# Edge weights, scans and a decay factor kept in PSUM, and a new order of VectorE's steps, in a graph-attention kernel on one Trainium2 core

## The chip, the cores and the metric

One NeuronCore of one Trainium2 chip runs the whole program in one launch. The metric is the device time of one execution in microseconds (us); the kernel before is given as the median of three timed executions.

## The reference, cut to what matters

A graph block with three layers of typed edge attention, then a linear attention, then a mixture of experts. 6250 nodes, 100000 edges sorted by their target, 256 features in 8 heads of 32. The change lies wholly in this part of each layer:

```python
scores = jnp.sum(q_dst * kt, axis=-1) / scale          # edge x head
scores = scores * mu[l].T[edge_type]
m = jax.ops.segment_max(scores, dst, num_segments=N)
e = jnp.exp(scores - m[dst])
s = jax.ops.segment_sum(e, dst, num_segments=N)
w = e / (s[dst] + 1e-10)
agg = jax.ops.segment_sum(V[src] * w[..., None], dst, num_segments=N)
```

## The kernel before, in words

Each layer has an edge stage (`build_edges`), a stage that builds the table of keys and values by source node and edge type, and a tail (projection, norms, feed-forward). The edge stage takes the edges in 832 visits of 128 edges against one block of 128 target nodes each. A step (`n`) is four visits, so 208 steps a layer and 624 in all; a round (`c`) is four steps, or 16 visits, after which one softmax maximum is carried on. The sums of a step run seven steps behind its products with the keys (LAG = 7, `old = n - LAG`), and the rows of ten steps lie in a ring in SBUF (RING = 10).

What each engine does in a step, in the order of its own queue, which is written out by hand:

- GpSimd issues four indirect DMAs (L733), each of which gathers 128 rows (key and value, 2 KB each) into the ring. It waits only for the ring: for the second gather matmul of ten steps before.
- TensorE: the first half of `gather_up` for step `old` (L832, L835, L836: the weighted values of two visits are brought to their nodes; it waits for "picked" of ScalarE and "weighed" of VectorE), half of `expand` for step `n + 1` (L818: queries to edges), the second half of `gather_up`, the second half of `expand`, and then one small matmul of the softmax's chain, another in each step of the round: `turn_scores` (L843, waits for the round's last reduce), `to_heads` (L849, waits for `spread_ends`), `turn_most` (L863, waits for `join_back`), `spread_gap` (L867, waits for the diagonal). `to_visits` (L856) stands right behind the first gather of the step after `to_heads`.
- VectorE: `add` of the step before (L926), `multiply` (L903: expanded queries in PSUM times keys in the ring), `add`, `reduce` (L909: sums by head), and as the last thing `weigh` for `old + 1` (L916: values in the ring times the edges' weights, which lie in the ring's last 8 columns). Between them stand the round's small steps: `scan_tiles` and `scan_back` (L943, L948) and `spread_ends` (L956) in the first step, `chain` (L967 to L970), `mask_heads` (L976), `enter_visits` (L982), `join`, `join_back` and `measure_gap` (L988, L993, L1005) in the second, `subtract` (L998) and `make_diag` (L1012) in the third, `rescale` (L934, L936) in the fourth.
- ScalarE: `carry` (L770: the other sum from PSUM to the table), `exponents` once a round (L780: exp of `less` into the ring), `measure_rows` (L757, four) and `choose` (L765) for the gather's selection matrix, a second `carry`, then `measure` and `choose_t` (L744, L750) for the expansion's.

PSUM: banks 0 to 3 take the expanded queries, A_BANK = 4 and 5 the first sum of each pair of visits (columns 0 to 263), B_BANK = 6 the second, MISC = 7 all small matmuls of the chain. The scans' results (`both`), the maximum (`most`), the weights and the decay lie in SBUF.

## Time and profile before

| | us |
|---|---|
| median of three timed executions | 7185.98 (7176.56 to 7204.36) |
| the profiled execution | 7182.54 |
| its span, first to last instruction | 7181.0 |
| TensorE busy, share of the span | 6204.1 (86%) |
| VectorE busy | 4778.0 (67%) |
| ScalarE busy | 3499.2 (49%) |
| GpSimd busy | 3013.3 (42%) |
| first and last L733, first layer | 353.9 and 1504.8 |
| the same, second layer | 2197.2 and 3346.9 |
| the same, third layer | 4040.6 and 5189.9 |

Engines in the rows: PE is TensorE's matmul, PEld its weight load, DVE VectorE, ACT ScalarE, POOL GpSimd. The shares are means over the span, in which the three edge stages alternate with stages of quite other limits; so the edge stages have to be read by themselves. "Idle before" is the time that an engine rested before an instruction, with what released it; "issue" is a rest in which it waited for nothing that the profile shows. A VectorE instruction's record overlaps the start of the next one a little, so what an instruction takes of the engine is read from start to start.

### The profile page before, as it was taken

The numbers are of one execution on the slowest core, as the hardware profiler recorded it, in microseconds if no ns is written. First come the engines' busy times: TensorE is split into PE (matmuls) and PEld (weight loads), VectorE is DVE, ScalarE is ACT, GpSimd is POOL, SyncE is SP. The second block draws the span as 40 slices with busy tenths as digits, with TensorE's granted clock in tenths as the row PEclk, the third lists the DMA queues.
The fourth block names the chain that finished last, engine by engine and source line by source line (L and its number), as shares of the span: only waits on it lengthen the run. The fifth ranks groups of instructions, "written<-read, shape, count | busy, mean of one in ns | idle before, by whom it ended". The sixth has DMA issues, their size and how long they took to land. (4 is left out here: it accounts for less than half of the span.)

```text
span 7181.0 us, 97031 instructions
## 1 busy us (share of the span) xinstructions
PE 6204.1 (86%) x25396; PEld 4188.4 (58%) x25396; DVE 4778.0 (67%) x9039; ACT 3499.2 (49%) x7980; POOL 3013.3 (42%) x3027
## 2 busy tenths in 40 slices
PE   0888998989978899988997889999989756999999
PEld 0855555556676555555666655655556423666666
DVE  4588998965556899987454688999845584232223
ACT  0567777742245777775223577777622211222223
POOL 1177777730015777775001477777700131000000
PEclk9999999989988999998998999999999997999999
DMA  5777777730057777774003877777600201000000
GB/s 147 257 241 216 219 218 217 220 93 32 29 194 253 215 220 222 220 216 144 29 29 122 277 212 217 221 220 222 199 24 32 70 26 24 23 23 23 23 23 18
DMA packets 603202, 1010.75 MB, mean 141 GB/s; under 512 B 113687, under 2 KB 436723, under 8 KB 602835
## 3 DMA queue, kind: packets, MB, share of 16 engines
q0 software_dynamic: 207120, 674.60, 30.9%
q1 hardware_dynamic: 379107, 318.02, 14.9%
q10 hardware_dynamic: 16608, 13.97, 0.6%
q8 instruction: 141, 2.31, 0.1%
q14 instruction: 226, 1.85, 0.1%
HBM read 847.70 MB, written 158.62 MB: 140 GB/s over the span
## 5 line engine op out<-in xcount | busy, mean ns | idle before, releaser
L733 POOL DMA_INDIRECT arena<-scratch_rows,idx_key x2496 | 2680.0, 1074 | 829.7 <-issue 750.9
L818 PE MATMUL psum<-table,arena 128*128 x4992 | 1357.3, 397 | 81.0 <-ACT arena L750 63.5
L818 PEld LDWEIGHTS psum<-table,arena 128*128 128x128 f32 x4992 | 970.9, 198 | 246.1 <-issue 91.2
L832 PE MATMUL psum<-arena 128*128 128x264 f32 x2496 | 840.7, 420 | 266.3 <-issue 249.5
L381 POOL TENSOR_TENSOR arena<-arena 128x4 f32<-128x4 f32 x117 | 24.0, 205 | 2355.8 <-DVE arena L353 2355.8
L903 DVE TENSOR_TENSOR arena<-psum,arena 128x1024 f32<-128x1024 f32 x624 | 756.1, 1212 | 290.2 <-DMA arena<-scratch_rows,idx_key 260.9
L770 ACT COPY table<-psum 128x264 f32 x1248 | 464.4, 372 | 949.9 <-PE psum L836 948.8
L836 PE MATMUL psum<-arena 128*128 128x264 f32 x2496 | 921.2, 452 | 0.0
L757 ACT ACTIVATE arena<-iota_row,keycol 128x128 bf16<-128x128 f32 x2496 | 794.8, 392 | 0.0
L916 DVE TENSOR_TENSOR arena<-arena 128x1024 f32<-128x1024 f32 x624 | 756.9, 1213 | 0.3
L909 DVE TENSOR_REDUCE arena<-arena 128x32 f32<-128x1024 f32 x624 | 752.3, 1206 | 0.5
L1641 PE MATMUL psum<-arena 128*128 128x512 f32 (+1 forms) x1664 | 697.1, 570 | 1.1 <-ACT arena L1134 1.1
L1724 ACT ACTIVATE arena<-psum,arena 128x512 f32<-128x512 f32 (+1 forms) x416 | 291.5, 751 | 803.5 <-PE psum L1641 803.0
L832 PEld LDWEIGHTS psum<-arena 128*128 128x128 f32 x2496 | 441.2, 197 | 412.3 <-issue 352.8
L926 DVE SCALAR_TENSOR_TENSOR table<-table,started,psum 128x264 f32 x1248 | 599.4, 480 | 82.2 <-PE psum L836 54.4
L1832 DVE SCALAR_TENSOR_TENSOR table<-psum,arena,table 128x256 f32<-128x256 f32 x416 | 172.5, 477 | 601.9 <-PE psum L1709 601.8
L1269 PE MATMUL psum<-arena,tail 128*128 128x512 f32 (+1 forms) x1248 | 529.7, 577 | 43.1 <-ACT arena L1134 43.0
L1285 PE MATMUL psum<-tail,arena 128*128 128x256 f32 x2352 | 514.6, 379 | 1.4 <-ACT arena L1314 1.4
L1641 PEld LDWEIGHTS psum<-arena 128*128 128x128 f32 x1664 | 307.3, 191 | 325.6 <-issue 318.1
L744 ACT ACTIVATE arena<-arena,minus_col 128x512 bf16<-128x512 bf16 x624 | 450.2, 721 | 86.1 <-DMA arena<-scratch_keyrow 86.1
L1134 ACT COPY arena<-psum 128x1024 f32<-128x1024 f32 x104 | 105.2, 1011 | 777.7 <-PE psum L1123 777.7
L1285 PEld LDWEIGHTS psum<-tail,arena 128*128 128x128 f32 x2352 | 446.4, 190 | 63.3 <-ACT arena L1314 2.9
(208 smaller groups left out, 8223.2 us busy)
## 6 DMA issues: line engine op xcount, KB each, us to landing
scratch_rows<-arena SPq DMA_DIRECT2D x294, 384.0 KB, 3.0
arena<-scratch_keyrow SPq DMA_DIRECT2D x624, 128.0 KB, 4.1
arena<-scratch_rows,idx_key POOLq DMA_INDIRECT x2496, 4.2
arena<-scratch_state SPq DMA_DIRECT2D x52, 512.0 KB, 3.8
scratch_state<-arena SPq DMA_DIRECT2D x39, 512.0 KB, 2.9
arena<-scratch_state POOLq DMA_DIRECT2D x147, 128.0 KB, 3.2
arena<-scratch_masks SPq DMA_DIRECT2D x156, 96.0 KB
arena<-in_x SPq DMA_DIRECT2D x1, 6656.0 KB, 21.6
```

Of the source, the lines that this page charges most:

```text
L733: pool.indirect_dma_start(out=slots(n)[:, q, 0:KV], out_offset=None, in_=dram.rows, in_offset=bass.IndirectOffsetOnAxis(ap=k.idx_key[:, m: ...
L757: ins = act.activation(apart[:, q, :], k.iota_row[:, :], ACT.Abs, scale=-1.0, bias=k.keycol[:, 4 * n + q:4 * n + q + 1])
L818: t = pe.matmul(k.psum[:, 2 * (n % 2) + q // 2, (q % 2) * D:(q % 2 + 1) * D], pick_t[n % 2][:, q, :], k.queries[:, ds(blocks[q], 1), :].re ...
L832: pe.matmul(k.psum[:, A_BANK + pair, 0:RW], pick[n % 2][:, 2 * pair, :], rows[:, 0], start=True, stop=True)
L836: pe.matmul(k.psum[:, ds(bank, 1), 0:RW].rearrange("p a n -> p (a n)"), pick[n % 2][:, 2 * pair + 1, :], rows[:, 1], start=False, stop=Tru ...
L903: dve.tensor_tensor(keys(n), k.psum[:, b:b + 2, :].rearrange("p b (q d) -> p (b q) d", d=D), keys(n), ALU.mult).then_inc(s["multiplied"], 1)
L909: dve.tensor_reduce(scores[n // 4 % 2][:, at:at + 4 * H].rearrange("p (q h) -> p q h", h=H), keys(n).rearrange("p q (h d) -> p q h d", h=H ...
L916: dve.tensor_tensor(rows, rows, along(slots(n)[:, :, KV:KV + H], 3, HD), ALU.mult).then_inc(s["weighed"], 1)
L926: dve.scalar_tensor_tensor(row, row, k.started[:, p:p + 1], k.psum[:, A_BANK + p % 2, 0:RW], ALU.mult, ALU.add).then_inc(s["added"], 1)
L1269: t = pe.matmul(k.psum[:, 6 + j % 2, 0:nodes], w1[:, f, j * P:(j + 1) * P], unitT[:, f, 0:nodes], start=(f == 0), stop=(f == 1))
L1285: t = pe.matmul(two_banks(k, 4)[:, q, :], hidden[:, j, q * P:(q + 1) * P], w2[:, j, :], start=(j == 0), stop=(j == J - 1))
L1641: t = pe.matmul(k.psum[:, bank + f2, 0:nodes], wts[:, 2 * e + f, f2 * P:(f2 + 1) * P], of[:, f, 0:nodes], start=(f == 0), stop=(f == 1))
```

## The change

The exponents are written by ScalarE first to 128 columns of PSUM bank 4, behind the sum (`weights`), and then a second time into the ring as before (for the sum of the weights); a new semaphore "written" marks the second. `weigh` reads the weights from PSUM. Both scans, the maximum's first half (`join`) and the decay factor are written to and read from the MISC bank; `most` in SBUF is only the final maximum. `less` has a place of its own. The decay and the weights become the first operand of their products. On ScalarE, `measure_rows` moves ahead of `exponents`. On VectorE, `subtract` and `make_diag` move behind the step's second add, and `weigh` moves ahead of `reduce` in three of four steps, so that `reduce` (and behind it the round's small steps) ends the step; in the step that needs a new round's weights, `weigh` stays last.

```diff
-    both, most = a.take([2 * P]), a.take([P])
-    less = both[:, 0:P]
+    less, most = a.take([P]), a.take([P])
...
+    weights = k.psum[:, A_BANK, RW:RW + P]
+
+    def misc(at, count):
+        return k.psum[:, MISC, at:at + count]
...
             def exponents(c):
                 act.wait_ge(s["less"], c + 1)
+                act.activation(weights, less, ACT.Exp, scale=-1.0).then_inc(s["weights"], 1)
...
-                ins.then_inc(s["weights"], 1)
+                ins.then_inc(s["written"], 1)
...
-                act.activation(decay, k.psum[:, MISC, factor_at:factor_at + H], ACT.Exp, scale=-1.0).then_inc(s["decay"], 1)
+                act.activation(misc(decay_at, H), misc(factor_at, H), ACT.Exp, scale=-1.0).then_inc(s["decay"], 1)
...
+                if 0 <= old + 1 < NQ:
+                    measure_rows(old + 1)
                 if n >= 6 and (n - 6) % 4 == 0 and (n - 6) // 4 < VK:
                     exponents((n - 6) // 4)
                 if 0 <= old + 1 < NQ:
-                    measure_rows(old + 1)
                     choose(old + 1)
...
                     pe.wait_ge(s["weighed"], n + 1)
+                    if n % 4 == 0:
+                        pe.wait_ge(s["written"], n // 4 + 1)
...
-                dve.tensor_tensor(rows, rows, along(slots(n)[:, :, KV:KV + H], 3, HD), ALU.mult).then_inc(s["weighed"], 1)
+                by = weights[:, 4 * at * H:4 * (at + 1) * H].rearrange("p (q h) -> p q h", h=H)
+                dve.tensor_tensor(rows, along(by, 3, HD), rows, ALU.mult).then_inc(s["weighed"], 1)
...
-                dve.tensor_tensor(row, row, along(decay, 2, HD), ALU.mult)
+                dve.tensor_tensor(row, along(misc(decay_at, H), 2, HD), row, ALU.mult)
...
-                if c:
-                    dve.wait_ge(s["weights"], c)
-                dve.tensor_tensor_scan(both[:, 0:P], masks[c % 3][:, 0, :], k.psum[:, MISC, turned_at:turned_at + P], -BIG,
+                dve.tensor_tensor_scan(misc(turned_at, P), masks[c % 3][:, 0, :], misc(turned_at, P), -BIG,
                                        ALU.add, ALU.max).then_inc(s["scanned"], 1)
...
-                if has and at == 2:
-                    subtract(c)
                 if n < NQ:
                     multiply(n)
...
                     add(2 * old, blocks[0])
+                if has and at == 2:
+                    subtract(c)
                 if has and at == 0:
                     scan_back(c)
                 if has and at == 1:
                     enter_visits(c)
+                if has and at == 2 and c:
+                    make_diag(c)
+                if 0 <= old + 1 < NQ and (old + 1) % 4:
+                    weigh(old + 1)
                 if n < NQ:
                     reduce(n)
...
-                if 0 <= old + 1 < NQ:
+                if 0 <= old + 1 < NQ and (old + 1) % 4 == 0:
                     weigh(old + 1)
```

## Rows read from the trace of the kernel before

**Rows 1.** The page, part 5; columns: instruction, count; busy us, mean ns; idle before, releasers.
```profile
L733 POOL DMA_INDIRECT arena<-scratch_rows,idx_key x2496 | 2680.0, 1074 | 829.7 <-issue 750.9
...
L903 DVE TENSOR_TENSOR arena<-psum,arena 128x1024 f32<-128x1024 f32 x624 | 756.1, 1212 | 290.2 <-DMA arena<-scratch_rows,idx_key 260.9
```
**Rows 2.** Source view of L903, first layer's edge stage: count, duration ns min/median/max, first and last start.
```profile
L903 DVE TENSOR_TENSOR arena<-psum,arena x208: 1190/1216/1226, 366.4 to 1508.9; 128x1024 f32<-128x1024 f32 x104
```
**Rows 3.** Timeline of all engines, 909 to 913 us; columns: start, duration, engine, instruction, [idle before].
```profile
909.95 1.20 DVE L916 TENSOR_TENSOR arena<-arena 128x1024 f32<-128x1024 f32 x1
...
910.15 1.82 POOL L733 DMA_INDIRECT arena<-scratch_rows,idx_key  x1 [0.30 <-issue]
...
911.48 1.21 DVE L903 TENSOR_TENSOR arena<-psum,arena 128x1024 f32<-128x1024 f32 x1
...
912.27 0.95 POOL L733 DMA_INDIRECT arena<-scratch_rows,idx_key  x1 [0.30 <-issue]
```
**Rows 4.** Timeline of VectorE, a fed round of the first layer, 406 to 432 us.
```profile
407.08 1.22 DVE L903 TENSOR_TENSOR arena<-psum,arena 128x1024 f32<-128x1024 f32 x1
...
408.55 0.49 DVE L926 SCALAR_TENSOR_TENSOR table<-table,started,psum 128x264 f32 x1
...
411.63 0.48 DVE L926 SCALAR_TENSOR_TENSOR table<-table,started,psum 128x264 f32 x1
...
412.33 1.19 DVE L903 TENSOR_TENSOR arena<-psum,arena 128x1024 f32<-128x1024 f32 x1
413.73 0.19 DVE L976 TENSOR_TENSOR arena<-own,psum 128x32 f32<-128x32 f32 x1 [0.20 <-PE psum L856]
...
415.95 0.35 DVE L993 SCALAR_TENSOR_TENSOR arena<-arena 128x128 f32<-128x128 bf16 x1
...
416.47 1.21 DVE L916 TENSOR_TENSOR arena<-arena 128x1024 f32<-128x1024 f32 x1
417.61 0.47 DVE L926 SCALAR_TENSOR_TENSOR table<-table,started,psum 128x264 f32 x1
...
418.21 1.20 DVE L903 TENSOR_TENSOR arena<-psum,arena 128x1024 f32<-128x1024 f32 x1
419.34 0.40 DVE L1012 TENSOR_SCALAR arena<-ident,arena 8x8 f32<-8x8 f32 x1
419.88 0.49 DVE L926 SCALAR_TENSOR_TENSOR table<-table,started,psum 128x264 f32 x1
...
427.77 1.22 DVE L903 TENSOR_TENSOR arena<-psum,arena 128x1024 f32<-128x1024 f32 x1
```
**Rows 5.** Timelines of TensorE's weight loads, 406 to 423 us, and 2644 to 2646 us.
```profile
411.79 0.30 PEld L832 LDWEIGHTS psum<-arena 128*128 128x128 f32 x2 [0.33 <-issue]
...
417.75 0.30 PEld L832 LDWEIGHTS psum<-arena 128*128 128x128 f32 x2 [1.07 <-issue]
...
2645.10 0.29 PEld L867 LDWEIGHTS psum<-arena 8*128 8x128 f32 x2 [0.33 <-issue]
2645.42 0.30 PEld L832 LDWEIGHTS psum<-arena 128*128 128x128 f32 x2
```
**Rows 6.** Timeline of ScalarE, the third step of the same fed round, 416 to 422 us.
```profile
419.45 0.38 ACT L770 COPY table<-psum 128x264 f32 x1 [1.51 <-PE psum L836]
...
421.23 0.72 ACT L765 ACTIVATE arena<-arena,ones 128x512 f32<-128x512 bf16 x1
```
**Rows 7.** Stretches of 100 and 1000 us; behind the engines' busy times: granted clock, DMA share, GB/s.
```profile
400.00:500.00 100.00, 89.61 (x368) 58.51 (x368) 93.15 (x160) 74.32 (x177) 76.59 (x72) 1.00 0.72 216
500.00:1500.00 1000.00, 904.65 (x3607) 590.46 (x3606) 902.98 (x1578) 718.59 (x1724) 779.07 (x720) 0.97 0.73 218
```
**Rows 8.** VectorE's timeline around a fall of the clock, and a stretch of two us within it.
```profile
899.08 1.19 DVE L903 TENSOR_TENSOR arena<-psum,arena 128x1024 f32<-128x1024 f32 x1
...
907.15 1.21 DVE L903 TENSOR_TENSOR arena<-psum,arena 128x1024 f32<-128x1024 f32 x1
...
900.00:902.00 2.00, 2.00 (x6) 1.21 (x5) 0.94 (x4) 1.17 (x5) 1.48 (x2) 0.50 0.78 241
```

More of the change, by code:

```diff
@@ L682, in build_edges @@
     names = "away apart pick_t expanded multiplied reduced weighed picked summed added carried cleared weights_in " \
-        "turned scanned spread chain_in chained handed masked entered joined most most_t less weights " \
+        "turned scanned spread chain_in chained handed masked entered joined most most_t less weights written " \
         "gap diag spread_gap decay rescaled " + \
@@ L933, in rescale @@
                 row = k.sums[:, ds(block, 1), 0:D].rearrange("p a (h d) -> p (a h) d", h=H)
-                dve.tensor_tensor(row, row, along(decay, 2, HD), ALU.mult)
+                dve.tensor_tensor(row, along(misc(decay_at, H), 2, HD), row, ALU.mult)
                 row = k.sums[:, ds(block, 1), D:RW].rearrange("p a h -> p (a h)")
-                dve.tensor_tensor(row, row, decay, ALU.mult).then_inc(s["rescaled"], 1)
+                dve.tensor_tensor(row, misc(decay_at, H), row, ALU.mult).then_inc(s["rescaled"], 1)
             def scan_tiles(c):
@@ L947, in scan_back @@
                 dve.wait_ge(s["scanned"], 2 * c + 1)
-                dve.tensor_tensor_scan(both[:, P:2 * P][:, ::-1],
+                dve.tensor_tensor_scan(misc(most_at, P)[:, ::-1],
                                        masks[c % 3].rearrange("p a s -> p (a s)")[:, 1:P + 1][:, ::-1],
-                                       both[:, 0:P][:, ::-1], -BIG, ALU.add, ALU.max).then_inc(s["scanned"], 1)
+                                       misc(turned_at, P)[:, ::-1], -BIG, ALU.add, ALU.max).then_inc(s["scanned"], 1)
             def spread_ends(c):
@@ L955, in spread_ends @@
                     dve.wait_ge(s["chain_in"], c)
-                dve.scalar_tensor_tensor(ends, along(both[:, P - 1:P + 1], 2, SC), -1.0e9, along(k.own[:, :], 1, 2),
+                dve.scalar_tensor_tensor(ends, along(misc(most_at - 1, 2), 2, SC), -1.0e9, along(k.own[:, :], 1, 2),
                                          ALU.max, ALU.mult).then_inc(s["spread"], 1)
@@ L985, in join @@
                 dve.wait_ge(s["entered"], c + 1)
-                if c:
-                    dve.wait_ge(s["most_t"], c)
-                dve.scalar_tensor_tensor(most, masks[c % 3][:, 1, :], enter[:, 0:1], both[:, P:2 * P],
+                dve.scalar_tensor_tensor(misc(most_at, P), masks[c % 3][:, 1, :], enter[:, 0:1], misc(most_at, P),
                                          ALU.add, ALU.max).then_inc(s["joined"], 1)
@@ L992, in join_back @@
                 dve.wait_ge(s["joined"], c + 1)
-                dve.scalar_tensor_tensor(most, masks[c % 3][:, 2, :], enter[:, 1:2], most,
+                if c:
+                    dve.wait_ge(s["most_t"], c)
+                dve.scalar_tensor_tensor(most, masks[c % 3][:, 2, :], enter[:, 1:2], misc(most_at, P),
                                          ALU.add, ALU.max).then_inc(s["most"], 1)
@@ L997, in subtract @@
                 dve.wait_ge(s["most_t"], c + 1)
-                dve.scalar_tensor_tensor(less, k.psum[:, MISC, most_at:most_at + P], -1.0e9, scores[c % 2],
+                if c:
+                    dve.wait_ge(s["written"], c)
+                dve.scalar_tensor_tensor(less, misc(most_at, P), -1.0e9, scores[c % 2],
                                          ALU.max, ALU.subtract).then_inc(s["less"], 1)
@@ L1038, in _ @@
                     mask_heads(c)
-                if has and at == 2 and c:
-                    make_diag(c)
                 if old >= 0:
```

9 lines of the change are left out of this document (5 added, 4 removed).

## Prediction, made before the change was run

> **What bounds the kernel now.** The page, its part 5 first: nothing else in the program is as busy as GpSimd's indirect loads of the edges' rows (L733), 2680.0 us in 2496 instructions, and the idle time in front of them, 829.7 us, is nearly all "issue" (750.9 us, or 0.30 us for each), so GpSimd waits for almost nobody [rows 1]. Its share of the whole span is low only because it rests outside the three edge stages. Then the source view of VectorE's product with the keys (L903), one of each of the 208 steps of a layer: the page has it wait 260.9 us for these very loads [rows 1]. From the ninth step (407.1 us) to the last (1508.9) a step takes (1508.9 - 407.1) / 199 = 5.537 us, a round of four steps 22.15 us [rows 2, 4]. GpSimd issues 16 loads a round. Without disturbance one takes 0.95 and 0.30 us to the next [rows 3], so 16 take 20.0 us; the mean is 1.074 and not 0.95 [rows 1], 16 x (1.074 + 0.30) = 22.0 us. That is the round's 22.15. **GpSimd's issue is the bound of the edge stage, and 2 us of its round are stretches of its instructions.**
>
> Where the stretches are: all engines' timeline shows the load that started 0.20 us into L916 (the product with the weights, two SBUF inputs) taking 1.82 us, and the next one, inside L903 (one input from PSUM), taking 0.95 us, though both VectorE instructions are 1.21 us long [rows 3]. L903 is as long and as frequent as L916, so what stretches is not VectorE's being busy but its second SBUF input.
>
> Who is next: for a while at each stage's start GpSimd is ahead, and VectorE runs as fast as its own work and TensorE allow. Such a fed round takes 427.77 - 407.08 = 20.69 us [rows 4]. So VectorE is next, 1.46 us below today's round, and GpSimd's clean 20.0 lies below that.
>
> **The change part by part.** (1) L916 takes the weights from bank 4, and scan_back, join, join_back and rescale take one operand from PSUM. Each then has one SBUF input. L903 is the same form as the new weigh, and it takes 1.21 us, as L916 does [rows 3], so I cost these edits at nothing in VectorE's time (from below nothing could be gained: the element rate is the same in both rows; for the upper end see the rivals). GpSimd's round falls from 22.15 to 20.0 and it is no longer the bound.
>
> The Trainium skill ("SBUF — State Buffer", Who interferes with whom) says that a VectorE instruction with two SBUF inputs holds up a GpSimd instruction that reads SBUF; the trace agrees (1.82 against 0.95 us). The same list also holds that tensor_tensor was not seen to stall descriptor generation, since that needs the write side; by that sentence this part would give back nothing. The row of 1.82 us speaks against it.
>
> (2) ScalarE writes the exponents twice, once to PSUM, once into the ring ("written", for which TensorE's gather now waits). That is one more activation a round; ScalarE rests 1.51 us before the carry of that step [rows 6], which covers it; the wait on "written" is over before weigh is, since weigh takes 1.21 us. In the same step measure_rows now stands ahead of the exponents; priced in (4c).
>
> (3) The waits of scan_tiles on "weights" and of join on "most_t" go: nothing is late there now, so nothing is gained.
>
> (4) The order on VectorE. This is what costs. TensorE is in order: a step's first gather (L832) stands behind the small matmul of the round's chain (L843, L849, L863), and each of these waits for what is now VectorE's last instruction of the step. Call A the start of the step's first add on VectorE. Constants: L903 1.13 (418.21 to 419.34); weigh and reduce 1.14 (416.47 to 417.61), ending 0.07 after the next one's start; an add 0.47 long, so 0.40 to the next start; subtract 0.20 (417.61 to 418.21 less the add) [rows 4]; VectorE's end to TensorE's load 0.07 (417.68 to 417.75) and the load to the sum's being ready 1.70 (417.75 to ScalarE's carry at 419.45) [rows 4 to 6]; a small matmul's load to the gather's load 0.32 (L867, 2645.10 to 2645.42), and the gather's load to mask_heads 1.94 (411.79 to 413.73) [rows 4, 5]. Today weigh is last and the small matmul is done under it: the gather's load is at A + 0.14 (417.75 against 417.61) to A + 0.16 (411.79 against 411.63) [rows 4, 5].
> (4a) First step of the round, reduce last: L843's load can start at A + 0.14, the gather at A + 0.46, the sum is ready at A + 2.16. VectorE gets there at A + 0.40 + 1.47 (407.08 to 408.55) = A + 1.87 [rows 4]. A wait of 0.29.
> (4b) Second step: L849 waits for spread_ends in the same way, the gather is at A + 0.46 instead of A + 0.16, and mask_heads, whose matmul stands behind the gather, moves from A + 2.10 (413.73 - 411.63; it already waits 0.20) to A + 2.40 [rows 4]: 0.30.
> (4c) Third step: L863 waits for join_back (415.95 + 0.35 = 416.30), its load is at 416.37, the gather at 416.69, and A would be 416.47: gather at A + 0.22, sum at A + 1.92. VectorE, with subtract moved behind the add, is there at A + 1.53 and waits 0.39. To the reduce it was 419.88 - 417.61 + 0.40 = 2.67; it becomes 1.92 + 0.40 + 0.20 (subtract) + the diagonal's 0.10 to 0.33 = 2.62 to 2.85, so +0.07 [rows 4]. What is late next is weigh: the exponents come behind carry and four measure_rows, 1.78 us (419.45 to 421.23, the same three kinds), and with 0.07 to finish and 0.07 to hand over 1.92 after the sum [rows 4, 6]. VectorE gets there after 0.40 + 0.20 + 0.10 to 0.33 + 1.14 = 1.84 to 2.07. A wait of 0 to 0.1: 0.05.
> (4d) Fourth step: weigh is last as today, nothing.
> Sum of the order: 0.29 + 0.30 + 0.07 + 0.05 = 0.71 us a round. Queued behind each of TensorE's waits are both gathers and the expansions; who waits for them is VectorE's add, as counted.
>
> **The sum.** New round: 20.69 + 0.71 = 21.40 us, 5.35 a step, above GpSimd's 20.0. Gain (22.15 - 21.40) / 4 = 0.187 us a step, x 597 steps (199 in each of three layers) = 112 us. The profiled execution took 7182.5 us, 3.4 below the median of 7186.0: 7070 in it, 7074 as a median. The stages outside the edges are untouched.
>
> **Rivals.**
> R1, the waits of (4) do not come or only in part, because gather or matmul start earlier than my constants say: the fed pace of today, 20.69. (22.15 - 20.69) / 4 x 597 = 218 us, 6968. For it: the waits are each 0.3 us, no more than the constants may be off together. Against: today's mask wait of 0.20, which my constants give, is in the fed round [rows 4]. GpSimd's clean 20.0 would be the floor of all, 22.15 - 20.0 = 2.15, 321 us, 6865.
> R2, the clock. In the first fed stretch TensorE's granted clock is 1.00, behind it 0.97 [rows 7]: 30 us in 1000 are lost in falls to the 1.2 GHz level, 0.67 us a round. One fall: in the round at 899.08 L903 to L903 takes 8.07 us instead of 5.88 (412.33 to 418.21), 2.19 more; it lasts some 6 us at half clock (one of its rows stands there), so 3 us are lost [rows 4, 7, 8], 0.73 per us lost. Today GpSimd runs on in a fall and the time is mostly won back; with VectorE as the bound it is not. If the falls stay as they are, 0.67 x 0.73 = 0.49 a round: 21.89, a gain of 39 us, 7147. I take fewer falls as likelier, since the one stretch without them is the one where VectorE never waits for loads.
> R3, on the other side, **slower**: the same mechanism, stronger. TensorE now rests before each small matmul, three times a round, and if that brings more falls, the gain of 0.75 us a round is gone once 0.75 / 0.73 = 1.03 us a round are lost, a mean clock under 0.952 in the stage. At 0.92 it is 1.7 us lost, 1.25 a round, 22.65: +75 us, 7261.
> R4, PSUM operands are dearer for VectorE. From rows: L926 with PSUM needs 0.40 for 264 columns, where L916's rate (1.14 for 1024) gives about 0.34: 0.06 each, and ten instructions a round make 0.6: 22.0, 22 us gain, 7164. Against it stand L903 and L916, equal at 1024 columns [rows 3].
> The Trainium skill ("VectorE: DVE Perf Modes", The TRN2 errata) gives VectorE a fixed 120 cycles with a PSUM source and 58 with an SBUF one, which is this rival's rule; its 62 cycles are an estimated 65 ns each. The equal rows of L903 and L916 do not show it.
> R5, the change doesn't do what it says: weigh still reads its rows from SBUF while GpSimd reads, and stretches it. Then GpSimd stays at 22.15, the 21.40 hides beneath: 7186, no change. The undisturbed load inside L903, which also reads rows from SBUF, speaks against it [rows 3].
>
> **How the numbers follow.** My forecast (7030 to 7115) 0.50; R1 0.18; R2 0.16; R4 0.04; R5 0.05; R3 0.07. About 0.5% (36 us) is what a measurement of this kernel can tell from no change, so faster means under 7150: forecast, R1, R4's half and 0.08 of R2, 0.78; same 0.15; slower 0.07. The range, 6950 to 7170, takes in R1 with 18 us for its own error, R2 and R4; R5, R3 and the tail below, 0.15, are left out.
>
> **What would show it.** L733's mean near 0.95 us with none at 1.8; GpSimd's idle time now put down to TensorE's gather (the ring is full); L903's waits for loads nearly gone, from 260.9 us to a few [rows 1]; instead VectorE's adds (L926's successor) wait some 0.3 us in the first and third step of a round, and mask_heads 0.5 us; TensorE's L843, L849 and L863 wait for VectorE in nearly all rounds; steps of 5.3 to 5.4 us; the clock nearer 1.00 in the edge stages. Steps of 5.17 us prove (4) wrong, a clock of 0.97 or less proves R2, weigh over 1.25 us proves R4. The forecast is wrong as a whole if L733 keeps its mean of 1.07.

## The result, and the profile after

The changed kernel takes 6960.83 us (median; 6955.26 to 6966.1) against 7184.52 for the kernel before beside it: a ratio of 0.9685, 95% interval 0.9663 to 0.9706. It is faster by 224 us, twice the 112 forecast, and 11 us above the lower end of the range (6950 to 7170); the rival R1 had said 6968. The profiled execution took 6959.58 us, its span 6958.0.

The page of the kernel after, part 5: instruction, count; busy us, mean ns; idle before, releasers.

```profile
L736 POOL DMA_INDIRECT arena<-scratch_rows,idx_key x2496 | 2359.7, 945 | 911.4 <-issue 663.5 <-PE psum L843 191.7 <-POOLq L66 56.2
...
L925 DVE TENSOR_TENSOR arena<-psum,arena 128x1024 f32<-128x1024 f32 x624 | 754.9, 1210 | 2.8 <-ACT psum L778 2.8
L910 DVE TENSOR_TENSOR arena<-psum,arena 128x1024 f32<-128x1024 f32 x624 | 753.4, 1207 | 78.2 <-DMA arena<-scratch_rows,idx_key 53.8 <-PE psum L823 24.4
```

L736 is the indirect load (L733 before), L910 the product with the keys (L903), L925 weigh (L916). The load's mean is 945 ns, from 1074 [rows 1], and GpSimd now waits 191.7 us for TensorE's gather, which frees the ring. L910's wait for the loads' data falls from 260.9 [rows 1] to 53.8 us. Weigh with its operand in PSUM takes 1.210 us, as before [rows 3].

Source view of L910, first layer's edge stage (count, duration ns min/median/max, first and last start), and the same two kinds of stretch as in [rows 7].

```profile
L910 DVE TENSOR_TENSOR arena<-psum,arena x208: 1190/1214/1225, 368.6 to 1435.2; 128x1024 f32<-128x1024 f32 x104
```

```profile
400.00:500.00 100.00, 93.01 (x382) 60.29 (x382) 95.89 (x167) 76.07 (x186) 72.42 (x77) 1.00 0.77 231
500.00:1400.00 900.00, 849.98 (x3492) 550.90 (x3492) 873.95 (x1526) 698.94 (x1711) 659.96 (x699) 1.00 0.79 235
```

207 steps take 1066.6 us, where they took 1142.5 [rows 2]: 75.9 us less in a layer, about 228 in three, so the whole gain lies in the edge stages (7182.54 - 6959.58 = 223). VectorE is busy 873.95 of 900 us (97%): it is the bound. TensorE's granted clock stays at 1.00 in the whole stage, where it was 0.97 [rows 7].

A round of the kernel after, VectorE's timeline from 703 to 724 us (start, duration, engine, instruction, [idle before]); L983 is mask_heads, L935 the adds, L916 reduce, L950 the first scan.

```profile
703.15 1.19 DVE L910 TENSOR_TENSOR arena<-psum,arena 128x1024 f32<-128x1024 f32 x1
704.67 0.19 DVE L983 TENSOR_TENSOR arena<-own,psum 128x32 f32<-128x32 f32 x1 [0.34 <-PE psum L863]
...
708.63 0.49 DVE L935 SCALAR_TENSOR_TENSOR table<-table,started,psum 128x264 f32 x1
709.03 1.22 DVE L910 TENSOR_TENSOR arena<-psum,arena 128x1024 f32<-128x1024 f32 x1
710.22 0.49 DVE L935 SCALAR_TENSOR_TENSOR table<-table,started,psum 128x264 f32 x1
...
710.96 1.20 DVE L916 TENSOR_REDUCE arena<-arena 128x32 f32<-128x1024 f32 x1
712.09 1.20 DVE L925 TENSOR_TENSOR arena<-psum,arena 128x1024 f32<-128x1024 f32 x1
...
719.55 0.42 DVE L950 TENSOR_TENSOR_SCAN psum<-arena,psum 128x128 f32<-128x128 bf16 x1
719.95 0.49 DVE L935 SCALAR_TENSOR_TENSOR table<-table,started,psum 128x264 f32 x1
...
723.73 1.19 DVE L910 TENSOR_TENSOR arena<-psum,arena 128x1024 f32<-128x1024 f32 x1
```

The round is 723.73 - 703.15 = 20.58 us; 21.40 was forecast. The waits behind the small matmuls are there, but small: 0.34 us for mask_heads (0.20 before [rows 4]; 0.50 forecast); 0.06 in the first step (719.95 - 719.55 = 0.40, where scan to add took 0.34 [rows 4]: 408.55 less the scan's start 408.21, which is 407.08 + 1.13; 0.29 forecast); 0.06 in the third (710.22 - 709.03 = 1.19 instead of 1.13; 0.39 forecast); and none before weigh there (712.09 - 710.96 = 1.13). Against the mask's wait of before, 0.14 + 0.06 + 0.06 = 0.26 us of waits a round are new. ScalarE's carries, which wait for the same sums, show when these were ready:

```profile
710.21 0.38 ACT L773 COPY table<-psum 128x264 f32 x1 [1.32 <-PE psum L843]
...
719.93 0.38 ACT L773 COPY table<-psum 128x264 f32 x1 [0.92 <-PE psum L843]
```

TensorE's weight loads in the same round, with the small matmuls L856 (to_heads), L870 (turn_most), L874 (spread_gap), L850 (turn_scores) and the gather behind each (L839).

```profile
702.58 0.10 PEld L856 LDWEIGHTS psum<-arena,sel 128*8 128x8 f32 x2 [0.74 <-DVE arena L963]
702.73 0.30 PEld L839 LDWEIGHTS psum<-arena 128*128 128x128 f32 x2
...
708.43 0.14 PEld L870 LDWEIGHTS psum<-ident,arena 128*128 128x128 f32 x1 [0.97 <-DVE arena L1000]
708.50 0.30 PEld L839 LDWEIGHTS psum<-arena 128*128 128x128 f32 x2
...
713.03 0.29 PEld L874 LDWEIGHTS psum<-arena 8*128 8x128 f32 x2 [0.33 <-issue]
713.36 0.30 PEld L839 LDWEIGHTS psum<-arena 128*128 128x128 f32 x2
...
718.16 0.14 PEld L850 LDWEIGHTS psum<-ident,arena 128*128 128x128 f32 x1 [0.60 <-DVE arena L916]
718.23 0.30 PEld L839 LDWEIGHTS psum<-arena 128*128 128x128 f32 x2
```

TensorE waits for VectorE at the step's end in front of L856, L870 and L850, as forecast; but the gather's load starts 0.07 (708.50 - 708.43, 718.23 - 718.16) to 0.15 us (702.73 - 702.58) behind the small load, not 0.32. The 0.32 is there only behind L874, the matmul from which the prediction had taken it (713.36 - 713.03 = 0.33).

### The profile page after: what moved, and what is told of

Read it like the earlier page. It is cut to its first block and busy times, and to the rows that moved or that the text cites. A ratio compares the mean times of both kernels' runs of the same rounds, so it can differ in the third digit from the quotient of the medians.

```text
span 6958.0 us, 97496 instructions
## 1 busy us (share of the span) xinstructions
PE 6147.8 (88%) x25396; PEld 4130.6 (59%) x25396; DVE 4772.9 (69%) x9039; ACT 3509.9 (50%) x8136; POOL 2692.2 (39%) x3027
## 3 DMA queue, kind: packets, MB, share of 16 engines
q8 instruction: 142, 2.33, 0.1%
## 5 line engine op out<-in xcount | busy, mean ns | idle before, releaser
L736 POOL DMA_INDIRECT arena<-scratch_rows,idx_key x2496 | 2359.7, 945 | 911.4 <-issue 663.5
L823 PE MATMUL psum<-table,arena 128*128 x4992 | 1319.0, 388 | 79.4 <-ACT arena L753 64.1
L823 PEld LDWEIGHTS psum<-table,arena 128*128 128x128 f32 x4992 | 948.4, 193 | 235.0 <-issue 86.1
L843 PE MATMUL psum<-arena 128*128 128x264 f32 x2496 | 903.7, 444 | 0.0
L839 PE MATMUL psum<-arena 128*128 128x264 f32 x2496 | 804.3, 404 | 12.9 <-DVE arena L925 6.2
L910 DVE TENSOR_TENSOR arena<-psum,arena 128x1024 f32<-128x1024 f32 x624 | 753.4, 1207 | 78.2 <-DMA arena<-scratch_rows,idx_key 53.8
L925 DVE TENSOR_TENSOR arena<-psum,arena 128x1024 f32<-128x1024 f32 x624 | 754.9, 1210 | 2.8 <-ACT psum L778 2.8
L916 DVE TENSOR_REDUCE arena<-arena 128x32 f32<-128x1024 f32 x624 | 752.2, 1205 | 0.4
L935 DVE SCALAR_TENSOR_TENSOR table<-table,started,psum 128x264 f32 x1248 | 603.7, 484 | 76.7 <-PE psum L843 45.8
L1652 PEld LDWEIGHTS psum<-arena 128*128 128x128 f32 x1664 | 307.3, 191 | 325.6 <-issue 318.0
L753 ACT ACTIVATE arena<-arena,ones 128x512 f32<-128x512 bf16 x624 | 450.4, 722 | 39.0 <-PE psum L823 19.0
```

Of the source, the lines that this page charges most:

```text
L736: pool.indirect_dma_start(out=slots(n)[:, q, 0:KV], out_offset=None, in_=dram.rows, in_offset=bass.IndirectOffsetOnAxis(ap=k.idx_key[:, m: ...
L823: t = pe.matmul(k.psum[:, 2 * (n % 2) + q // 2, (q % 2) * D:(q % 2 + 1) * D], pick_t[n % 2][:, q, :], k.queries[:, ds(blocks[q], 1), :].re ...
L839: pe.matmul(k.psum[:, A_BANK + pair, 0:RW], pick[n % 2][:, 2 * pair, :], rows[:, 0], start=True, stop=True)
L843: pe.matmul(k.psum[:, ds(bank, 1), 0:RW].rearrange("p a n -> p (a n)"), pick[n % 2][:, 2 * pair + 1, :], rows[:, 1], start=False, stop=Tru ...
L910: dve.tensor_tensor(keys(n), k.psum[:, b:b + 2, :].rearrange("p b (q d) -> p (b q) d", d=D), keys(n), ALU.mult).then_inc(s["multiplied"], 1)
L916: dve.tensor_reduce(scores[n // 4 % 2][:, at:at + 4 * H].rearrange("p (q h) -> p q h", h=H), keys(n).rearrange("p q (h d) -> p q h d", h=H ...
```

## Experiments

**The theories.** A is the prediction's: a second SBUF input of VectorE's instructions stretches GpSimd's loads, and the operands in PSUM are what ends that. The rivals set beside it in the first runs give the gain to the new order or to something that comes with it. C was formed after the first four runs: with operands in SBUF a load is stretched only if it *starts inside* weigh; how often it does depends on the distances between the weighs, and the old order has unlucky ones. (The third possibility in the expectation of the second run had named this, with too small a gain.) All ratios are to the kernel before, timed beside each.

### Operands against order

The change with weigh last in all four steps:

```diff
-                if 0 <= old + 1 < NQ and (old + 1) % 4:
-                    weigh(old + 1)
...
-                if 0 <= old + 1 < NQ and (old + 1) % 4 == 0:
+                if 0 <= old + 1 < NQ:
                     weigh(old + 1)
```

> The changed kernel with weigh put back as the last thing of VectorE's step in all four steps; all operands stay in PSUM. Theory A (GpSimd's loads are no longer stretched, VectorE's own work is the bound, the order matters little): a round of 20.5 to 20.7 us, within 0.2% of the changed kernel, ratio to before 0.966 to 0.971, loads at 0.95 us. Theory B (the earlier weigh is what lets TensorE start sooner, and that is the gain): most of the 224 us come back, ratio 0.985 to 1.0. My predicted waits, had they been real, would make this one faster than the changed kernel by 0.7 us a round, 112 us.

Measured: 6963.68 us, ratio 0.9688 (0.9671 to 0.9704), loads of 945 ns. With the operands in PSUM the whole gain is there with weigh last. The 0.7 us a round that the prediction's waits would have brought here (112 us) are not: the two kernels are 3 us apart. Its VectorE waits 0.26 us for the sum in the third step (0.06 in the change) and 0.21 for the mask (0.34); so the two orders come out at the same pace.

The kernel before with the change's order on VectorE and ScalarE, all operands where they were in SBUF:

```diff
+                if 0 <= old + 1 < NQ and (old + 1) % 4:
+                    weigh(old + 1)
                 if n < NQ:
                     reduce(n)
...
-                if has and at == 2:
-                    subtract(c)
                 if n < NQ:
                     multiply(n)
...
-                if has and at == 2 and c:
-                    make_diag(c)
                 if old >= 0:
...
                     add(2 * old, blocks[0])
+                if has and at == 2:
+                    subtract(c)
...
+                if has and at == 2 and c:
+                    make_diag(c)
```

> The kernel before with only the new orders on VectorE and ScalarE; weights, scans and decay stay in SBUF. Theory A: loads still stretched, mean 1.05 to 1.09 us, ratio 0.995 to 1.005. Theory B: the gain comes from here, ratio near 0.97. A third possibility, that another place of weigh meets fewer starts of loads: mean of a load below 1.03 and ratio 0.98 to 0.99.

Measured: 6966.7 us, 0.9695 (0.9676 to 0.9714). Here A fails: with no operand moved to PSUM the whole gain is there as well. The lines view of its loads:

```profile
L733 POOL DMA_INDIRECT arena<-scratch_rows,idx_key x2496 | 2459.1, 985 | 820.7 <-issue 758.8 <-POOLq L66 56.2 <-PE psum L837 5.6
```

They are still stretched, but by 40 ns in the mean and not by 129 (985 and 1074 against 945). A round of GpSimd's is then 16 x (0.985 + 0.30) = 20.56 us: just VectorE's pace. The clock is 1.00 here too.

The change with only the weights in PSUM; the scans, the maximum and the decay back in SBUF:

```diff
-                dve.tensor_tensor_scan(misc(turned_at, P), masks[c % 3][:, 0, :], misc(turned_at, P), -BIG,
+                dve.tensor_tensor_scan(both[:, 0:P], masks[c % 3][:, 0, :], misc(turned_at, P), -BIG,
...
-                dve.tensor_tensor(row, along(misc(decay_at, H), 2, HD), row, ALU.mult)
+                dve.tensor_tensor(row, along(decay, 2, HD), row, ALU.mult)
```

> The changed kernel with scans, maximum and decay back in SBUF; only the edges' weights are in PSUM. Theory A in its strict form (weigh alone stretches the loads): ratio 0.967 to 0.971, mean of a load 0.945 to 0.955. Rival (the short instructions with two SBUF inputs hold loads up too once weigh does not): mean 0.96 to 0.98, loads of 1.1 to 1.4 us beside the scans; but as a round of loads would still be under 20.6 us, the time moves by less than 0.3%.

Measured: 6962.7 us, 0.9687 (0.9671 to 0.9703), loads of 948 ns: for the time, of the operands only weigh's matters.

The change with weigh alone reading its weights from the ring again:

```diff
-                    dve.wait_ge(s["weights"], c + 1)
+                    dve.wait_ge(s["written"], c + 1)
...
-                dve.tensor_tensor(rows, along(by, 3, HD), rows, ALU.mult).then_inc(s["weighed"], 1)
+                dve.tensor_tensor(rows, along(slots(n)[:, :, KV:KV + H], 3, HD), rows, ALU.mult).then_inc(s["weighed"], 1)
```

> The changed kernel with weigh reading the weights from the ring in SBUF again; scans, maximum and decay stay in PSUM. Theory A: GpSimd is the bound again, mean of a load 1.05 to 1.09, ratio 0.995 to 1.005. If the scans had a share in the stretches, ratio 0.98 to 0.995.

Measured: 6995.01 us, 0.9729 (0.9709 to 0.9749), loads of 994 ns. A had expected nearly the time of before; the new order held it near the gain, 28 us above the kernel with the order alone (why, the table below shows).

### Where a load meets weigh

This is what C was read from. VectorE's weighs and GpSimd's loads of the kernel before, the first three steps of a round from 562 us:

```profile
562.94 1.22 DVE L916 TENSOR_TENSOR arena<-arena 128x1024 f32<-128x1024 f32 x1
...
568.92 1.21 DVE L916 TENSOR_TENSOR arena<-arena 128x1024 f32<-128x1024 f32 x1
...
573.45 1.21 DVE L916 TENSOR_TENSOR arena<-arena 128x1024 f32<-128x1024 f32 x1
```

```profile
563.80 1.18 POOL L733 DMA_INDIRECT arena<-scratch_rows,idx_key  x1 [0.30 <-issue]
565.28 0.95 POOL L733 DMA_INDIRECT arena<-scratch_rows,idx_key  x1 [0.30 <-issue]
...
569.03 1.92 POOL L733 DMA_INDIRECT arena<-scratch_rows,idx_key  x1 [0.30 <-issue]
...
573.76 1.72 POOL L733 DMA_INDIRECT arena<-scratch_rows,idx_key  x1 [0.30 <-issue]
```

A load that starts in the first 1.1 us of weigh ends some 0.82 us behind weigh's end, whenever it started (563.80 + 1.18 = 564.98 against 564.16; 569.03 + 1.92 = 570.95 against 570.13; 573.76 + 1.72 = 575.48 against 574.66). Between 600 and 1400 us of this trace 112 of the 113 loads that start within 1.1 us of a weigh's start take more than 1.0 us, and 5 of the 463 others. So a stretched load *sets* the loads behind it: with 0.30 between two and 0.95 for each they start 2.32, 3.57, 4.82 and 6.07 us after that weigh's start (565.28 - 562.94 = 2.34 is the first). The next weigh comes 568.92 - 562.94 = 5.98 us later, and 6.07 falls 0.1 us into it, where the loss is nearly the largest there is (0.97 us); the third comes 4.53 later (573.45 - 568.92), and 4.82 falls 0.3 into it. Of 120 rounds (counted as in the table below), the second step's weigh is met in 108 and the third's in 112; the third's mostly at 0.3 us, the second's at places that vary more. The first and the fourth are met in 80 each.

The least edit that C names: in the kernel before, only weigh ahead of reduce in three of four steps:

```diff
+                if 0 <= old + 1 < NQ and (old + 1) % 4:
+                    weigh(old + 1)
                 if n < NQ:
                     reduce(n)
...
-                if 0 <= old + 1 < NQ:
+                if 0 <= old + 1 < NQ and (old + 1) % 4 == 0:
                     weigh(old + 1)
```

> The kernel before (all operands in SBUF) with weigh ahead of reduce in three of four steps and nothing else of the change. New theory C (timing): loads are stretched only as far as they happen to start inside weigh; how often they do hangs on the distances between the weighs of a round, and once VectorE is the slower of the two, the loads settle where they lose just the difference. Its distances are those of the order-only kernel within 0.2 us, so C expects a round of 20.5 to 20.7 us, ratio 0.967 to 0.973, mean of a load 0.98 to 0.99. Theory D (subtract and the diagonal behind the add, or ScalarE's order, are what helped): ratio 0.99 to 1.0.

Measured: 6958.91 us, 0.968 (0.966 to 0.970), loads of 982 ns. One move in the order and no operand in PSUM gives the full 224 us. Its weighs and the loads that start inside one or just outside, 703 to 721 us:

```profile
703.31 1.20 DVE L916 TENSOR_TENSOR arena<-arena 128x1024 f32<-128x1024 f32 x1
...
708.60 1.22 DVE L916 TENSOR_TENSOR arena<-arena 128x1024 f32<-128x1024 f32 x1
...
715.24 1.20 DVE L916 TENSOR_TENSOR arena<-arena 128x1024 f32<-128x1024 f32 x1
...
718.93 1.22 DVE L916 TENSOR_TENSOR arena<-arena 128x1024 f32<-128x1024 f32 x1
```

```profile
708.25 0.95 POOL L733 DMA_INDIRECT arena<-scratch_rows,idx_key  x1 [0.30 <-issue]
709.51 1.13 POOL L733 DMA_INDIRECT arena<-scratch_rows,idx_key  x1 [0.31 <-issue]
...
714.83 0.95 POOL L733 DMA_INDIRECT arena<-scratch_rows,idx_key  x1 [0.30 <-issue]
716.08 1.20 POOL L733 DMA_INDIRECT arena<-scratch_rows,idx_key  x1 [0.30 <-issue]
...
720.08 0.94 POOL L733 DMA_INDIRECT arena<-scratch_rows,idx_key  x1 [0.30 <-issue]
```

The distances are now 5.29, 6.64 and 3.69 us. Loads start 0.91 and 0.84 us into the second and third of these weighs, near their ends, and lose 0.18 and 0.25; 708.25 and 714.83 lie just ahead of a weigh and are not touched. The same places are met round after round, with a loss that is just what GpSimd has over.

Its counterpart, the other moves without weigh (subtract, make_diag and measure_rows as in the change, weigh last):

```diff
-                if has and at == 2:
-                    subtract(c)
...
                     add(2 * old, blocks[0])
+                if has and at == 2:
+                    subtract(c)
...
+                if has and at == 2 and c:
+                    make_diag(c)
                 if n < NQ:
                     reduce(n)
```

> The kernel before with the change's other moves (subtract and make_diag behind the add, measure_rows ahead of the exponents) but weigh last in all steps, operands in SBUF. C: the distances from the second step's weigh to the third's and fourth's are close to those of before; followed through, loads lose about 2 us a round, a round of 21.9 to 22.1 us, ratio 0.993 to 1.0. D: ratio 0.97.

Measured: 7218.98 us, 1.0039 (1.0027 to 1.0052), loads of 1089 ns, clock 0.97. These moves are no part of the gain; C had said 0.993 to 1.0. The trace shows where the 0.4% goes. The third step's weigh (L917) now comes 4.86 us behind the second's, so that the load at 4.82 starts just ahead of it, and it is stretched all the same, in full:

```profile
641.26 1.21 DVE L917 TENSOR_TENSOR arena<-arena 128x1024 f32<-128x1024 f32 x1
...
646.12 1.20 DVE L917 TENSOR_TENSOR arena<-arena 128x1024 f32<-128x1024 f32 x1
```

```profile
646.09 2.06 POOL L733 DMA_INDIRECT arena<-scratch_rows,idx_key  x1 [0.31 <-issue]
```

In 120 rounds the third step's weigh is met 99 times, 69 of them by a load that starts up to 0.06 us ahead of its record. "Starts inside" is therefore right only to a few hundredths of a us. This run and e1_weigh_last have the same order; with the operands in PSUM it takes 0.9688 and the loads 945 ns. That is the operands' own effect where the order is bad.

### Pauses: more work as a test of the phase

If distances decide, useless work on VectorE at the right place should make the kernel *faster*. The edit is each time a reduction of 128 constants (0.20 us from start to start) in the kernel before; behind weigh in the third, the second and the first step:

```diff
+                if has and at == 2:
+                    dve.tensor_reduce(idle, k.iota_row[:, :], AX, ALU.add)
```

> The kernel before with one useless VectorE instruction of 0.2 us (a sum over 128 constant columns, one SBUF input) behind weigh in the third step of each round. More work on VectorE. C: the pause shifts the next weighs against the loads, which then settle at their end: a round of about 20.9 us, faster than before, ratio 0.970 to 0.980, mean of a load near 1.0. Any theory in which VectorE's or GpSimd's work alone counts: ratio 1.00 to 1.005.

> The same useless instruction, put behind weigh in the second step instead. The same work in another place. C: the excess stays, since the loads still start early in the second and third steps' weighs: a round of 21.4 to 22.3 us, ratio 0.98 to 1.005, clearly above the run with the pause in the third step. If both pauses give the same time, it is not the place that counts and C falls.

> The kernel before with the useless 0.2 us instruction behind weigh in the first step of each round. Theory C with what the last runs' rows show: a load that starts inside weigh ends 0.81 us after it, so that the following loads start 2.32, 3.57, 4.82 and 6.07 us after that weigh's start. From the first step's weigh to the second's it is 5.97 us, so the load meets it 0.10 us after its start and loses 0.96; with the pause the distance is 6.17, the load starts 0.10 us before weigh and loses nothing, and the next at 1.15 loses nothing either. C expects a round of 20.8 to 21.4 us in place of 22.15: ratio 0.970 to 0.985, against 1.000 and 1.002 for the same pause in the third and the second step. If it also gives 0.998 to 1.004, the distances aren't the cause and C falls.

Measured: third step 7190.77 us, 0.9997 (0.9984 to 1.001), 1079 ns; second step 7210.85 us, 1.0019 (1.0003 to 1.0036), 1088 ns; first step 7195.38 us, 1.0002 (0.9991 to 1.0013), 1081 ns. By the words of their expectations these runs speak against C: the third and the second were to lie clearly apart and are 0.2% apart, and with the first at 0.998 to 1.004 C was to fall. What follows was read from the traces afterwards. The second is in C's range: its 0.2 us puts the next weigh 4.73 us behind the second's, and 4.82 falls 0.1 into it, where it loses most. The third was to be faster; a likely reason, not shown, is that the distances had been taken from the one round of [rows 4], where the third step's weigh comes 4.94 us behind the second's (416.47 to 421.41) and not 4.53. For the first, VectorE's timeline shows why (L1061 is the pause, L904 the product with the keys, L977 mask_heads):

```profile
656.79 0.28 DVE L1061 TENSOR_REDUCE arena<-iota_row 128x1 f32<-128x128 f32 x1
...
657.68 1.19 DVE L904 TENSOR_TENSOR arena<-psum,arena 128x1024 f32<-128x1024 f32 x1
658.88 0.19 DVE L977 TENSOR_TENSOR arena<-own,psum 128x32 f32<-128x32 f32 x1
```

mask_heads follows L904 by 1.20 us, not by 1.40 as in [rows 4], with no wait: the pause used up the 0.20 us that mask_heads waits anyway. The distance to the next weigh stayed at 5.98 us, so the edit did not change what it was to test. Hence the pause behind mask_heads, once and twice:

```diff
                     mask_heads(c)
+                    dve.tensor_reduce(idle[:, 0:1], k.iota_row[:, :], AX, ALU.add)
+                    dve.tensor_reduce(idle[:, 1:2], k.iota_row[:, :], AX, ALU.add)
```

> The kernel before with the useless 0.2 us instruction behind mask_heads in the second step, ahead of the add, so that the distance from the first step's weigh to the second's goes from 5.97 to 6.17 us. C: the load that met the second weigh 0.10 us after its start now starts some 0.1 us before it and is not held; a round of 20.8 to 21.4 us, ratio 0.970 to 0.985, and no more starts at 0.12 us in the second step's weigh. If distances are not the cause: 1.000 to 1.004, as with the three pauses elsewhere.

> The same with two such instructions, 0.4 us: distance 6.37 us. The load starts 0.3 us before the second weigh and the next one 0.95 us after its start, which costs it 0.12 instead of 0.96. C: a round of 20.9 to 21.5 us, ratio 0.973 to 0.988; still faster than the kernel before with 0.4 us more work a round on VectorE. Without C: 1.000 to 1.008.

Measured: one pause 7197.32 us, 1.0013 (1.0004 to 1.0023), 1074 ns; two pauses 7115.91 us, 0.9898 (0.9881 to 0.9914), 1045 ns. With one, which C had put at 0.970 to 0.985, the distance grew from 5.98 only to 6.05 us: part of the pause was swallowed again, and the loads then start some 0.04 us into weigh and lose 1.04. With two it is 6.24, and the load at 6.07 is over the edge. VectorE's weighs of the first and second step (L917) and GpSimd's loads (L734) of the kernel with two pauses:

```profile
738.24 1.22 DVE L917 TENSOR_TENSOR arena<-arena 128x1024 f32<-128x1024 f32 x1
...
744.48 1.21 DVE L917 TENSOR_TENSOR arena<-arena 128x1024 f32<-128x1024 f32 x1
```

```profile
738.42 1.86 POOL L734 DMA_INDIRECT arena<-scratch_rows,idx_key  x1 [0.30 <-issue]
...
744.35 0.95 POOL L734 DMA_INDIRECT arena<-scratch_rows,idx_key  x1 [0.30 <-issue]
745.60 0.95 POOL L734 DMA_INDIRECT arena<-scratch_rows,idx_key  x1 [0.31 <-issue]
```

The load at 744.35 starts 0.13 us ahead of weigh instead of 0.1 inside it and stays at 0.95; the next starts 1.12 us in, too near the end to lose anything. So it goes in 80 of 120 rounds. In the other 40 the second step's weigh is still met, 27 times by a load that starts up to 0.06 us ahead of it:

```profile
612.92 1.21 DVE L917 TENSOR_TENSOR arena<-arena 128x1024 f32<-128x1024 f32 x1
```

```profile
612.89 2.06 POOL L734 DMA_INDIRECT arena<-scratch_rows,idx_key  x1 [0.30 <-issue]
```

What the loads lose in this weigh falls from 0.75 us a round to 0.29. A kernel with 0.4 us more work a round on VectorE is 77 us faster. That is beside the point for speed, but none of the theories without the phase gives that sign. The gain is below what C had put (0.973 to 0.988): the 40 rounds above are one reason, and the third step's weigh is met as before and the first's costs more (0.52 against 0.38 us).

### A tighter order, with and without PSUM

The 0.34 us of mask_heads can be filled: mask_heads behind the second add, enter_visits behind weigh, measure_gap behind the next step's first add. On the change:

```diff
+                if has and at == 2:
+                    measure_gap(c)
                 if n < NQ:
                     multiply(n)
...
-                if has and at == 1:
-                    mask_heads(c)
...
                 if has and at == 1:
-                    enter_visits(c)
+                    mask_heads(c)
...
                     weigh(old + 1)
+                if has and at == 1:
+                    enter_visits(c)
...
                     join_back(c)
-                    measure_gap(c)
```

> The changed kernel with three of VectorE's small instructions moved in the second step: mask_heads behind the second add (it waited 0.34 us for TensorE), enter_visits behind weigh, measure_gap behind the next step's first add. VectorE's own round falls from 20.58 to 20.0 to 20.2 us, and GpSimd's clean round is 20.0. With operands in PSUM no load is stretched, so C expects 20.1 to 20.3 us a round, 50 to 75 us below the changed kernel, ratio 0.957 to 0.962. If the changed kernel's bound were something else than VectorE, the ratio stays at 0.968.

The same order, with all operands in SBUF:

> The same three moves and the change's order, but all operands in SBUF as before. C: VectorE's round of 20.0 to 20.2 us leaves GpSimd no room to lose any, so the stretches bind again: 20.4 to 21.1 us a round, ratio 0.963 to 0.977, slower than the run with the operands in PSUM by 0.4% or more. If the place of the operands did not matter, both are equal.

Measured: in PSUM 6905.9 us, 0.960 (0.9584 to 0.9616), loads of 948 ns; in SBUF 7067.46 us, 0.9829 (0.9811 to 0.9848), loads of 1026 ns. The first is as expected and shows that VectorE was the change's bound. The second is slower than the first, as C said, but above its range (0.963 to 0.977). The lines view of the loads, of the kernel in PSUM and then of that in SBUF:

```profile
L736 POOL DMA_INDIRECT arena<-scratch_rows,idx_key x2496 | 2366.1, 948 | 853.1 <-issue 709.7 <-PE psum L843 87.2 <-POOLq L66 56.1
```

```profile
L733 POOL DMA_INDIRECT arena<-scratch_rows,idx_key x2496 | 2560.7, 1026 | 821.3 <-issue 726.3 <-POOLq L66 56.2 <-PE psum L837 38.9
```

The first is the fastest kernel of the study, 55 us below the change. The second has the same order and is 2.3% slower: this is what the operands in PSUM are worth once VectorE's pace comes near GpSimd's clean 20.0 us, and the distances are other ones again.

**All kernels together.** The table counts, in steps 41 to 200 of all three layers (120 rounds a kernel), what the loads take above 0.947 us when they start between 0.06 us ahead of a weigh's start and 1.1 us behind it; the mean for each of the round's four weighs, in us.

| kernel | 1st | 2nd | 3rd | 4th | sum | a round takes |
|---|---|---|---|---|---|---|
| before | 0.38 | 0.75 | 0.66 | 0.24 | 2.04 | 22.18 |
| e6, other moves | 0.52 | 0.78 | 0.74 | 0.28 | 2.32 | 22.45 |
| e7, pause in the third | 0.41 | 0.81 | 0.64 | 0.33 | 2.19 | 22.30 |
| e7b, pause in the second | 0.45 | 0.79 | 0.75 | 0.33 | 2.32 | 22.43 |
| e8, pause in the first | 0.47 | 0.77 | 0.66 | 0.29 | 2.19 | 22.31 |
| e10, behind mask_heads | 0.37 | 0.84 | 0.62 | 0.25 | 2.09 | 22.19 |
| e11, twice | 0.52 | 0.29 | 0.66 | 0.14 | 1.61 | 21.67 |
| e9, tight, SBUF | 0.44 | 0.27 | 0.37 | 0.17 | 1.25 | 21.35 |
| e4, weigh from the ring | 0 | 0.20 | 0.58 | 0.01 | 0.79 | 20.79 |
| e2, order only | 0 | 0.20 | 0.30 | 0.01 | 0.51 | 20.66 |
| e5, weigh early | 0 | 0.20 | 0.25 | 0.01 | 0.45 | 20.59 |
| the change | 0 | 0 | 0 | 0 | 0 | 20.62 |
| v1, tight, PSUM | 0 | 0 | 0 | 0 | 0 | 20.27 |

Sixteen undisturbed loads take 16 x (0.947 + 0.305) = 20.03 us. In every kernel with weigh's weights in SBUF, 20.03 and the sum make up the round to within 0.13 us: the stretches in weigh are the whole difference. In e2, e4 and e5 the loads meet the same two weighs in all 120 rounds, in e2 and e5 so late (0.8 to 0.9 us in) that GpSimd comes out at VectorE's pace. In the others with weights in SBUF the meetings vary from round to round. That is why places followed from one round's distances missed in four of the five runs with pauses, though the sum always holds.

## Why the prediction was wrong in size

**What bounds the kernel** held: GpSimd's loads were the bound at 22.15 us a round, stretched where they start inside a VectorE instruction with two SBUF inputs; freed, they take 0.945 us, and the bound passes to VectorE. The Trainium skill ("SBUF — State Buffer", Who interferes with whom) holds that tensor_tensor was not seen to stall descriptor generation. By that sentence nothing would have come back; here it does not hold: 112 of 113 loads begun in the first 1.1 us of such an instruction were stretched, and in one and the same order the loads' mean fell from 985 to 948 ns when only weigh's second operand went to PSUM (e2_order_only against e3_only_weights_psum).

**Part (1), the operands,** was rightly sized (945 ns, weigh 1.210 us; R4 and R5 are out), but it is sufficient, not necessary. The view of [rows 3] showed one stretched load; how the loads come to start there round after round was not asked. Weigh ahead of reduce, which part (4) booked as a cost alone, gives the gain by itself.

**Part (4), the order,** is the step that failed. It priced the order at 0.71 us a round, and e1_weigh_last, with weigh put back, should have been faster by that; it runs at the same pace (20.61 and 20.62 us a round). The term that was wrong is one: the small matmul's load to the gather's load, taken as 0.32 from L867 [rows 5]. In the changed kernel it is 0.07 behind L850 and L870 and 0.15 behind L856, in nearly all of 153 rounds; only behind L874, the same matmul as L867, is it 0.33. L867 makes two weight loads of another shape, and in the kernel before the gather behind L843, L849 and L863 had as a rule to wait for weigh (its load comes 0.7 to 1.2 us behind theirs, in the median), so its rows do not show the hand-over.
- (4a): the wait is 0.06 and not 0.29. (4b): 0.14 and not 0.30.
- (4c): the sum is ready at A + 1.58 (710.21 - 708.63) and not A + 1.92, the wait for it is 0.06 and not 0.39, from add to reduce it takes 2.33 (710.96 - 708.63) and not 2.62 to 2.85, and weigh waits for nothing, for a predicted 0.05.
- With 0.07, 0.15 and 0.07 in place of 0.32 the prediction's own sum becomes 0.04 + 0.13 - 0.18 + 0.05 = 0.04: a round of 20.73 and a gain of (22.15 - 20.73) / 4 x 597 = 212 us, where 224 was measured. The load to the sum, 1.70, was right (718.23 to the carry at 719.93, 708.50 to 710.21).

The fed pace, 20.69, was read from one round [rows 4], and its third step holds a rest of 0.41 us: L1012 to the add takes 419.88 - 419.34 = 0.54 there, against 0.13 in the round from 559 us (571.79 to 571.92) and in the median of 153 rounds. What it waits for the profile does not show. The forecast is not touched by it, since (4c) puts its own 2.62 to 2.85 in place of the whole stretch; R1 is, since it takes 20.69 as it stands. Without it VectorE's own round is 20.28, with the 0.26 of real waits 20.54, and 20.58 was measured. 20.58 gives 234 us by the prediction's formula; 228 was measured over the whole stages.

**Parts (2) and (3)** cost nothing, as said.

**The rivals.** R1, that the waits come only in part, is what happened, and its 6968 is 7 us off; but it got there by a fed pace 0.41 too long and no waits at all, so its closeness is in part luck. R2 and R3 are out: the clock rose to 1.00, as it also did with the order alone and with weigh last. Does the gain come through the clock (0.97 to 1.00)? The trace of before says no: of 120 rounds of loads, 83 had no fall of the clock in them and took 22.19 us in the mean, 37 had one and took 22.06. A fall did not lengthen the round while GpSimd was the bound, and the stretches alone make up the difference (the table above). The rise goes along with the gain. What a fall would cost the changed kernel no run shows, since its edge stages had none. R4's working also has a slip: L916's rate gives 264 x 1.14 / 1024 = 0.29 us, not 0.34, so its price would have been 0.11 an instruction; weigh at 1.210 rules out either.

**The signs that were listed**: the load's mean of 0.945, GpSimd waiting for the ring, the product's wait for data nearly gone (53.8 us), and TensorE waiting for VectorE at all three small matmuls all came. Mask_heads waits 0.34 and not 0.5 us; a step is 5.15 us and not 5.3 to 5.4, and the prediction had named 5.17 as what would prove (4) wrong.

## What to carry to other kernels

A periodic engine that is held up only where its instruction *starts inside* another's can meet it at the same place again and again, since the stretch itself sets where the next ones start. Before a gain is put down to a cheaper operand, compare the distances between the blocking instructions with the blocked engine's own grid; a reorder can give as much, and loses it again with the next reorder, while an operand in PSUM makes the loads independent of it (6905.9 against 7067.46 us in the same order). And take a hand-over from rows in which nothing else can be what is waited for, and a pace from several rounds: one odd pair of loads made half the gain disappear here.

## What the runs showed of the hardware

- An indirect load issued by GpSimd ends about 0.82 us behind the end of a VectorE product of 1.21 us with two SBUF inputs if it starts in its first 1.1 us, however early (112 of 113 in 800 us of the kernel before); one that starts 0.13 us ahead of it takes its normal 0.95.
- The edge is not sharp. In the eleven kernels with weigh's weights in SBUF, 601 loads start between 0.03 us ahead of weigh's recorded start and 0.02 us behind it; 164 of them are stretched, by up to 1.1 us.
- Adding 0.4 us of work a round to VectorE made the kernel 1.0% faster (0.9898).
- A small matmul's weight load is followed by the next gather's load 0.07 us later (128x128, one load), 0.15 us (128x8) or 0.33 us (two loads of 8x128).
- Products and scans take the same time with one operand in PSUM as with both in SBUF (weigh 1213 and 1210 ns; the second scan, 128 columns, 418 and 421 ns).
- Falls of TensorE's clock did not lengthen the rounds of a stage that GpSimd's loads bound (22.06 us with a fall, 22.19 without).
